# Weighted value rows of two graph-attention layers: formed once beside the projections and fetched per head, in place of per head on GpSimd

## The chip, the cores and the metric

The kernel runs on one core of a Trainium2 chip. The metric is the device time of one execution in microseconds (us). TensorE multiplies matrices, VectorE and ScalarE work on tiles element by element, GpSimd can do the same, SyncE issues most of the transfers. In the rows of the profile they are PE (PEld for its weight loads), DVE, ACT, POOL and SP.

## The reference

Four residual layers on `x` (2048 rows of 512) with one 2048 x 2048 adjacency `adj` of zeros and ones. Two of the layers are graph attentions, and the change touches only these. Cut to what matters:

```python
seq = (x @ W_seq).reshape(N, H, DH)                   # layer 0: H = 16 heads of 32; layer 3: 8 heads of 64
scores = score1[:, :, None] + score2[:, None, :]      # one number per row plus one per column, per head
scores = leaky_relu(scores, 0.2), masked where adj is 0
attn = softmax(scores, axis=-1)
hidden = einsum('hij,jhd->ihd', attn, seq)
```

## The kernel before

An attention weight is the exponential of a leaky ReLU of s1[i] + s2[j]. Its exponential is one of two products of a row factor and a column factor, by the sign of the sum. So the kernel never forms the 2048 x 2048 weights: it forms a mask of zeros and ones (is the sum positive, and is there an edge) and multiplies it with **weighted value rows**, the value rows times exp(s2) for the one sign and times exp(0.2 s2) for the other ("sides"). A column of ones rides along for the softmax's denominator. To keep precision in 16-bit matmuls, each weighted row is split into terms: layer 0 into 2 float16 terms, a high one and the rest times 2048; layer 3 into 3 bfloat16 terms.

**Projections** (`build_projection`, once for each attention). 16 tiles of 128 rows pass a pipeline whose stages lag each other by a fixed number of tiles; each engine's order is written by `staged_tiles`. For tile t: VectorE takes the layer norm's statistics (L138 to L147), GpSimd finishes its coefficients (L153, L164), ScalarE normalises (L170), TensorE transposes (L414), ScalarE copies out (L336), TensorE multiplies with the weights (L424) and the score weights (L429), VectorE takes the values and scores out of PSUM (L364 to L369). GpSimd sums squares of the values (L305, L308) for a range check, in layer 3 also the values themselves (L314). Behind the last tile VectorE clips the scores and bounds their range (L380 to L407), while ScalarE forms all exponentials (L344, L345). During the first projection, GpSimd's queue loads the transposed adjacency.

**Attention** (`build_attention`). For each head, columns are worked through in chunks: layer 0 has 2 chunks of 1024 for each of 16 heads, layer 3 has 4 chunks of 512 for each of 8 heads, so 32 chunks in both. For a chunk, SyncE's queue broadcasts a row of s1 (L592). Then come 4 blocks of masks: ScalarE forms the signs (L706, in layer 0 three of a block's four; the fourth is VectorE's, L724), VectorE combines them with the adjacency (L729; in layer 3 also the complement, L736), TensorE multiplies a block with the weighted rows (L796, L803). A block's buffer is free for the next chunk when TensorE has used it. After the second block of the next chunk VectorE takes the sums of a chunk out of PSUM ("evacuates": L753 and L756, or L749), and GpSimd finishes the rows: times the row factors (L652), sum of both sides (L656), reciprocal (L659), product (L663). The sums have two buffers, so VectorE's evacuation of chunk g waits until GpSimd has finished chunk g - 2.

GpSimd also makes the weighted rows of the next head in `make_parts` (L627 to L638), in 4 blocks of 4 row tiles for each head, interleaved by hand with `rows_out`: two blocks for each chunk in layer 0, one in layer 3. The four blocks of head 0 come first. In layer 0 a block is 5 instructions: weighted row, high term, rest, scaled rest, and a negated copy (`minus`) of one side.

## Time and profile before

| | |
|---|---|
| median of 3 runs | 2044.11 us (2043.91 to 2045.25) |
| span of the profiled execution | 2042.3 us; no time beside it is given for that execution, the median of the runs is 1.8 us above it |
| busy, share of the span | PE 77%, DVE 69%, POOL 65%, ACT 47% |
| first projection, first attention | about 2 to 105 us, 141 to 777 us |
| second projection, second attention | about 1335 to 1421 us, 1422 to 1941 us |

The span runs from the first to the last instruction. The shares are means over stages with different limits; the two attentions together fill more than half of the span and must be read by themselves.

### The profile page before, as it was taken

Reading aid. Unit: us, or ns where it says so; the run is one execution under the profiler, and the core shown is the slowest. Engines: PE = TensorE matmul, PEld = TensorE weight load, DVE = VectorE, ACT = ScalarE, POOL = GpSimd, SP = SyncE. Lnnn points to the kernel's source line nnn. Section 1 sums busy time; section 2 is a strip of 40 time slices with the busy share of each in tenths; the row PEclk is TensorE's granted clock in tenths of the full one; section 3 lists DMA queues with packets and bytes.
Section 4 is the critical chain, followed back from the end, with each engine's and each line's share of the span. In section 5 each row is a group of like instructions: output and inputs, shape, how many; then the busy total and the mean of one; then the engine's idle time right before and its main releaser. Section 6 shows DMA issues by size and latency. Waiting matters only on the chain. (4 is left out here: it accounts for less than half of the span.)

```text
span 2042.3 us, 41626 instructions
## 1 busy us (share of the span) xinstructions
PE 1570.5 (77%) x15478; PEld 1183.7 (58%) x15478; DVE 1402.1 (69%) x1438; ACT 953.9 (47%) x1315; POOL 1322.2 (65%) x1070
## 2 busy tenths in 40 slices
PE   7938666766676676779966989987678777787878
PEld 4518666766676673334432434454677777777766
DVE  4379878777787874746653232133899999999874
ACT  2218665666576553711113110123566666666543
POOL 4679988888888883424431000068999999998423
PEclk9969888888888888989987999998799999999989
DMA  9201100000000002334440012200000000000033
GB/s 225 58 21 33 33 23 32 23 33 22 33 33 23 33 12 83 107 140 155 144 143 22 0 42 80 70 6 13 11 17 22 17 17 17 22 17 17 11 94 103
DMA packets 40236, 102.35 MB, mean 50 GB/s; under 512 B 4448, under 2 KB 5344, under 8 KB 37984
## 3 DMA queue, kind: packets, MB, share of 16 engines
q1 hardware_dynamic: 34384, 70.66, 10.9%
q0 software_dynamic: 5696, 29.36, 4.8%
q8 instruction: 128, 2.10, 0.4%
q14 instruction: 28, 0.23, 0.0%
HBM read 91.23 MB, written 17.17 MB: 53 GB/s over the span
## 5 line engine op out<-in xcount | busy, mean ns | idle before, releaser
L796 PE MATMUL att_ps_sums<-att_parts,all_sym_or_hidden 128*128 128x132 f16 (+1 forms) x6144 | 825.5, 244 | 319.8 <-POOL att_minus L638 147.0
L796 PEld LDWEIGHTS att_ps_sums<-att_parts,all_sym_or_hidden 128*128 128x128 bf16 x6144 | 621.9, 106 | 353.1 <-issue 206.6
L706 ACT ACTIVATE all_sym_or_hidden<-att_s_wide,keep_step_bias 128x1024 bf16<-128x1024 f32 x384 | 406.4, 1137 | 254.2 <-PE att_ps_sums L803 209.9
L729 DVE TENSOR_TENSOR all_sym_or_hidden<-all_sym_or_hidden,all_adj_t 128x3072 bf16<-128x3072 bf16 (+1 forms) x256 | 484.2, 1891 | 6.9 <-ACT all_sym_or_hidden L706 6.9
L803 PE MATMUL att_ps_sums<-att_minus,all_adj_t 128*128 128x66 f16 x4096 | 432.2, 206 | 0.0
L706 ACT ACTIVATE all_sym_or_hidden<-all_lonely_wide,keep_step_bias 128x512 bf16<-128x512 f32 x512 | 327.5, 711 | 180.2 <-PE att_ps_sums L803 171.7
L803 PEld LDWEIGHTS att_ps_sums<-att_minus,all_adj_t 128*128 128x128 bf16 x4096 | 398.6, 105 | 0.0
L803 PE MATMUL att_ps_sums<-att_parts,all_sym_or_hidden 128*128 128x195 bf16 x2048 | 390.0, 259 | 0.0
L736 DVE TENSOR_TENSOR all_sym_or_hidden<-all_adj_t,all_sym_or_hidden 128x2048 bf16<-128x2048 bf16 x128 | 227.8, 1780 | 4.4
L803 PEld LDWEIGHTS att_ps_sums<-att_parts,all_sym_or_hidden 128*128 128x128 bf16 x2048 | 209.4, 102 | 2.4
L724 DVE SCALAR_TENSOR_TENSOR all_sym_or_hidden<-att_s_wide,keep_neg_s,all_adj_t 128x1024 bf16<-128x1024 f32 x128 | 196.7, 1537 | 8.6 <-ACT all_sym_or_hidden L706 8.6
L298 POOL MEMSET keep_values<- 128x256 f32 (+1 forms) x2 | 0.9, 439 | 242.4 <-POOLq L1404 242.1
L652 POOL TENSOR_TENSOR att_sums<-att_sums,keep_row_exps 128x528 f32<-128x528 f32 (+1 forms) x64 | 135.4, 2116 | 28.0 <-DVE att_sums L749 27.7
L627 POOL TENSOR_TENSOR att_weighted<-keep_values,keep_exp_s 128x264 f32 (+3 forms) x96 | 123.4, 1285 | 14.9 <-POOL att_minus L638 9.1
L1104 PE MATMUL norm_prod_hi<-gcn_h_parts,all_sym_or_hidden 128*128 128x512 f16 x256 | 98.8, 386 | 34.1 <-PEq L1291 34.1
L628 POOL TENSOR_TENSOR att_parts<-keep_values,keep_exp_s 128x264 f16 (+3 forms) x96 | 123.5, 1286 | 0.0
L659 POOL TENSOR_TENSOR att_sums<-att_sums,all_neg_one 128x8 f32<-128x8 f32 (+1 forms) x64 | 110.9, 1732 | 11.7 <-POOL att_sums L656 11.7
L753 DVE TENSOR_SCALAR att_sums<-att_ps_sums 128x528 f32<-128x528 f32 x32 | 22.6, 707 | 133.9 <-POOL all_sym_or_hidden L663 130.8
L1104 PE MATMUL lin_prod_hi<-gcn_h_parts,all_adj_t 128*128 128x512 f16 x256 | 98.0, 383 | 20.2 <-DMA lin_bias<-in_b 20.2
L1104 PE MATMUL second_prod_hi<-gcn_z_parts,all_adj_t 128*128 128x512 f16 x256 | 99.8, 390 | 7.4 <-PEq L1355 4.1
L1104 PE MATMUL second_prod_lo<-gcn_z_parts,all_adj_t 128*128 128x512 f16 x256 | 99.7, 389 | 0.0
L1104 PE MATMUL norm_prod_lo<-gcn_h_parts,all_sym_or_hidden 128*128 128x512 f16 x256 | 98.7, 386 | 0.0
(172 smaller groups left out, 2530.5 us busy)
## 6 DMA issues: line engine op xcount, KB each, us to landing
att_s_wide<-s_rows SPq DMA_DIRECT2D x32, 512.0 KB, 3.9
lin_adj_rows<-in_adj POOLq DMA_DIRECT2D x16, 1024.0 KB, 5.1
all_adj_t<-in_adj_t POOLq DMA_DIRECT2D x4, 2048.0 KB, 32.5
all_lonely_wide<-s_rows SPq DMA_DIRECT2D x32, 256.0 KB, 3.2
all_sym_or_hidden<-in_x SPq DMA_DIRECT2D x16, 256.0 KB, 7.5
out_x<-in_x SPq DMA_DIRECT2D x16, 256.0 KB, 2.8
after_l<-out_x SPq DMA_DIRECT2D x16, 256.0 KB, 2.8
lin_x<-after_l SPq DMA_DIRECT2D x16, 256.0 KB, 2.8
```

What stands on the lines that cost most here:

```text
L627: nc.gpsimd.tensor_tensor(weighted[:], v_rows, exps, ALU.mult)
L628: link(nc.gpsimd.tensor_tensor(part(0), v_rows, exps, ALU.mult))
L652: nc.gpsimd.tensor_tensor(x, x, row_exps[:, its, :, bass.ds(head, 1)] .broadcast_to([P, IT, 2, c1]), ALU.mult).then_inc(row_step, 1)
L659: nc.gpsimd.tensor_tensor(x[:, :, 1, 0:1], x[:, :, 0, dh:dh + 1], neg_one[:].unsqueeze(1).broadcast_to([P, IT, 1]), ALU.pow).then_inc(row_ ...
L706: op = nc.scalar.activation(mask[b][:, q, :], s1_wide[k % 2][:], ACT.Relu, bias=step_bias[:, j, bass.ds(head, 1)], scale=STEP_SCALE)
L724: nc.vector.scalar_tensor_tensor(out=mask[b][:, q, :], in0=s1_wide[k % 2][:], scalar=keep["neg_s2"][:, j, bass.ds(head, 1)], in1=adj_t[:, ...
L729: nc.vector.tensor_tensor(mask[b][:, 0:q, :], mask[b][:, 0:q, :], adj_t[:, b * JB:b * JB + q, cols], ALU.min).then_inc(mask_made, 1)
L736: nc.vector.tensor_tensor(other[b], adj_t[:, b * JB:(b + 1) * JB, c * CW:(c + 1) * CW], mask[b], ALU.subtract).then_inc(other_made, 1)
L753: nc.vector.tensor_scalar(sums[k % 2], by_term[:, :, :, 1, :], 1.0 / LO_SCALE, None, ALU.mult).then_inc(lo_out, 1)
L796: nc.tensor.matmul(out[:, 0:width], mask[b][:, q, it * P:(it + 1) * P], parts[u][:, j, 0:width], start=(opens_bank and q == 0), stop=(j == ...
L803: mm = nc.tensor.matmul(out[:, side:2 * side], rest_of, b_terms, start=False, stop=(j == T - 1), skip_group_check=True)
L1104: mm = self.nc.tensor.matmul(out[par][:], self.matrix[:, j, bass.ts(t, P)], self.parts[:, j, n, :], start=(j == 0), stop=(j == T - 1))
```

## The change

The weighted rows of all heads are formed tile by tile in the projections, by VectorE and ScalarE, directly behind the tile's values. Each tile is stored in a DRAM scratch (`parts0`, `parts3`), ordered by head. In the attention, SyncE's queue fetches the rows of the next head during the present one, with one transfer for each head into one of two buffers. `make_parts` is gone, and GpSimd only finishes rows. The negated copy is a third group of columns of the same buffer. The clip of the scores moves into the copy out of PSUM, the exponentials become two small instructions for each tile. Some semaphores of the first attention's output stage are cleared one stage later. The diff, cut to its core:

```diff
@@ build_projection
+                def store_parts(t, pair, par):
+                    sp.wait_ge(parts_made, t + 1)
+                    sp.dma_start(parts_dram[t], part_tile[par].rearrange("p h c -> p (h c)"))\
+                        .then_inc(part_stored[par], 16)
...
+                               store=store_parts, store_lag=8)
...
+                for par in range(2):
+                    sp.wait_ge(part_stored[par], 16 * (T // 2))
...
-                staged_tiles(act, (0, normed), (1, transposed_out), (4, rows_copy))
+                def exps(t, pair, par):
+                    act.wait_ge(values_out, t + 3)
+                    consts["settle"](act)
+                    nc.scalar.activation(exp_s2[:, t, :, 0], s12[:, t, heads:], ACT.Exp)
+                    nc.scalar.activation(exp_s2[:, t, :, 1], s12[:, t, heads:], ACT.Exp,
+                                         scale=SLOPE).then_inc(tile_exps, 1)
+
+                def high(t, pair, par):
+                    act.wait_ge(weighed, t + 1)
+                    if later(t):
+                        act.wait_ge(part_stored[par], 16 * pair)
+                    nc.scalar.activation(term(par, 0), by_side(par), ACT.Copy,
+                                         scale=1.0 if terms == 3 else 1.0 / LO_SCALE).then_inc(high_made, 1)
+
+                def middle(t, pair, par):
+                    act.wait_ge(rest_made, t + 1)
+                    nc.scalar.copy(term(par, 1), by_side(par)).then_inc(middle_made, 1)
+
+                staged_tiles(act, (0, normed), (1, transposed_out), (4, rows_copy), (3, high),
+                             *([(4, middle)] if terms == 3 else []), (2, exps))
...
+                def weigh(t, pair, par):
+                    dve.wait_ge(tile_exps, t + 1)
...
+                    if terms == 3:
...
+                        nc.vector.tensor_tensor(by_side(par), v_rows, exps, ALU.mult).then_inc(weighed, 1)
+                    else:
...
+                        for s in range(2):
+                            op = nc.vector.scalar_tensor_tensor(out=by_side(par)[:, :, s, :], in0=v_rows[:, :, s, :],
+                                                                scalar=LO_SCALE, in1=exps[:, :, s, :],
+                                                                op0=ALU.mult, op1=ALU.mult)
+                        op.then_inc(weighed, 1)
+
+                def low_of_two(t, pair, par):
+                    dve.wait_ge(high_made, t + 1)
+                    for s in range(2):
+                        op = nc.vector.scalar_tensor_tensor(out=term(par, 1)[:, :, s, :], in0=term(par, 0)[:, :, s, :],
+                                                            scalar=-LO_SCALE, in1=by_side(par)[:, :, s, :],
+                                                            op0=ALU.mult, op1=ALU.add)
+                    op.then_inc(low_made, 1)
+                    dve.wait_ge(low_made, t + 1)
+                    consts["settle"](dve)
+                    nc.vector.tensor_scalar(part_tile[par][:, :, 2 * cols:3 * cols], part_tile[par][:, :, cols:2 * cols],
+                                            -1.0, None, ALU.mult).then_inc(parts_made, 1)
+
+                def rest_of_three(t, pair, par):
+                    dve.wait_ge(high_made, t + 1)
+                    nc.vector.tensor_tensor(by_side(par), by_side(par), term(par, 0), ALU.subtract).then_inc(rest_made, 1)
+
+                def low_of_three(t, pair, par):
+                    dve.wait_ge(middle_made, t + 1)
+                    nc.vector.tensor_tensor(term(par, 2), by_side(par), term(par, 1),
+                                            ALU.subtract).then_inc(parts_made, 1)
...
-                staged_tiles(dve, (0, stats), (1, weights_by_head), (2, out))
+                staged_tiles(dve, (0, stats), (1, weights_by_head), (2, out),
+                             *([(5, low_of_three), (4, rest_of_three)] if terms == 3 else [(4, low_of_two)]), (3, weigh))
@@ build_attention
+                        if c == 1 and not (last and head_in_pair == 1):
+                            load_parts(2 * pair + head_in_pair + 1, 1 - head_in_pair, first and head_in_pair == 0)
+
+                def load_parts(head, u, fresh):
+                    if not fresh:
+
+                        sp.wait_ge(masks_used, NB * NCH * (head - 1))
+                    sp.dma_start(parts[u][:], parts_dram[:, :, bass.ds(head * wide_row, wide_row)]
+                                 .rearrange("t p c -> p t c")).then_inc(parts_loaded[u], 16)
+
+                load_parts(0, 0, True)
...
-                            if c == 0:
-                                pe.wait_ge(parts_ready, NB * (2 * pair + u) + b + 1)
+                            if c == 0 and b == 0:
+                                pe.wait_ge(parts_loaded[u], 16 * (pair + 1))
```

A row of `parts0` is 198 float16 numbers (396 bytes) for each row tile, partition and head, one of `parts3` 390 bfloat16 numbers (780 bytes).

On SyncE's queue the start of the first attention looked like this before: only the broadcasts of s1.

```order
L592 DMA att_s_wide<-s_rows 128x1024 x2
L592 DMA att_s_wide<-s_rows 128x1024 [waits att0_mask_made] x2
L578 UNCONDITIONAL_BRANCH
L578 ISA
L592 ISA [waits att0_mask_made]
L592 DMA att_s_wide<-s_rows 128x1024
```

Now the rows of head 0 stand ahead of the first broadcast, and the rows of each later head behind the broadcast for the second chunk of the head before it, with a wait for TensorE (L694 is `load_parts`).

```order
L694 DMA att_parts<-parts 128x16x198
L684 DMA att_s_wide<-s_rows 128x1024 x2
L694 DMA att_parts<-parts 128x16x198
L684 DMA att_s_wide<-s_rows 128x1024 [waits att0_mask_made] x2
L694 DMA att_parts<-parts 128x16x198 [waits att0_masks_used]
```

The first broadcast has moved behind one fetch, and the queue has gained a transfer for each head.

On VectorE, one tile of the first projection's loop ended before with these rows, the values and scores out of PSUM (the statistics of the same step stand ahead of them).

```order
L364 ISA [waits proj0_projected]
L364 COPY keep_values<-proj_ps_v 128x16x32
L368 COPY proj_s_tile<-proj_ps_s 128x32 [waits proj0_rows_turned]
L369 ISA
L369 COPY proj_s<-proj_ps_s 128x32
L87 REGISTER_ALU
```

Now the same step goes on with `low_of_two` of the tile two steps back (L449, L455) and `weigh` of the one before (L441).

```order
L421 ISA [waits proj0_projected]
L421 COPY keep_values<-proj_ps_v 128x16x32
L424 REGISTER_ALU
L425 COPY proj_s_tile<-proj_ps_s 128x32 [waits proj0_rows_turned]
L426 ISA
L426 TENSOR_SCALAR proj_s<-proj_ps_s 128x32
L447 ISA
L449 SCALAR_TENSOR_TENSOR all_sym_or_hidden<-all_sym_or_hidden 128x16x33 [waits proj0_high_made]
L449 SCALAR_TENSOR_TENSOR all_sym_or_hidden<-all_sym_or_hidden 128x16x33
L455 TENSOR_SCALAR all_sym_or_hidden<-all_sym_or_hidden 128x16x66 [waits proj0_low_made]
L430 REGISTER_ALU
L441 ISA [waits proj0_low_made,proj0_tile_exps]
```

Between the values of one tile and the statistics of the next stand now five more instructions (the two of L441 follow the last row shown), with waits for ScalarE.

On ScalarE the same loop had three instructions for a tile before, L170, L336 and L340. Now `high` (L393) and the two exponentials (L385, L386) stand behind them, ahead of the next tile's L170.

```order
L170 ACTIVATE proj_h<-all_sym_or_hidden,proj_ln_shift,proj_ln_rstd 128x512
L375 ISA
L376 COPY proj_ht<-proj_ps_t 128x512 [waits proj0_h_transposed]
L379 ISA
L380 ISA [waits proj0_rows_turned]
L380 COPY all_sym_or_hidden<-proj_ps_r 32x128
L390 REGISTER_ALU
L392 REGISTER_ALU [waits proj0_weighed]
L393 ACTIVATE proj_part_tile<-all_sym_or_hidden 128x16x2x33 [waits proj0_part_stored1]
L383 REGISTER_ALU
L385 ISA [waits proj0_values_out]
L385 ACTIVATE keep_exp_s<-proj_s 128x16
```

ScalarE's queue has gained a wait for VectorE's last instruction of the step and one for a store.

## Rows read from the trace of the kernel before

**Rows 1.** Busy time by stretch: first attention, second, first projection, second.

```profile
core 0: us, PE busy (x) PEld busy (x) DVE busy (x) ACT busy (x) POOL busy (x), PEclk, DMA share, GB/s
170.41:760.25 589.84, 411.36 (x7652) 399.61 (x7653) 458.01 (x302) 379.86 (x360) 528.24 (x414) 0.85 0.08 28
1461.45:1885.11 423.66, 333.76 (x3486) 314.37 (x3485) 419.92 (x271) 279.12 (x436) 396.72 (x244) 0.95 0.06 18
30.00:98.00 68.00, 68.00 (x299) 40.92 (x298) 24.75 (x90) 18.24 (x39) 41.16 (x52) 1.00 0.51 115
1345.00:1405.00 60.00, 60.00 (x266) 36.22 (x265) 22.22 (x85) 18.52 (x38) 53.17 (x63) 1.00 0.00 0
```

**Rows 2.** VectorE's timeline, first attention: first evacuation, and the last beat but one.

```profile
170.41 0.69 DVE L753 TENSOR_SCALAR att_sums<-att_ps_sums 128x528 f32<-128x528 f32 x1
...
760.25 0.71 DVE L753 TENSOR_SCALAR att_sums<-att_ps_sums 128x528 f32<-128x528 f32 x1 [4.52 <-POOL all_sym_or_hidden L663]
760.99 0.71 DVE L756 TENSOR_TENSOR att_sums<-att_ps_sums,att_sums 128x528 f32<-128x528 f32 x1
761.62 1.48 DVE L724 SCALAR_TENSOR_TENSOR all_sym_or_hidden<-att_s_wide,keep_neg_s,all_adj_t 128x1024 bf16<-128x1024 f32 x1
763.02 1.75 DVE L729 TENSOR_TENSOR all_sym_or_hidden<-all_sym_or_hidden,all_adj_t 128x3072 bf16<-128x3072 bf16 x1
764.69 1.27 DVE L724 SCALAR_TENSOR_TENSOR all_sym_or_hidden<-att_s_wide,keep_neg_s,all_adj_t 128x1024 bf16<-128x1024 f32 x1
765.89 2.17 DVE L729 TENSOR_TENSOR all_sym_or_hidden<-all_sym_or_hidden,all_adj_t 128x3072 bf16<-128x3072 bf16 x1
```

**Rows 3.** GpSimd's timeline, end of the first attention: one chunk's rows, undisturbed.

```profile
772.78 1.09 POOL L652 TENSOR_TENSOR att_sums<-att_sums,keep_row_exps 128x528 f32<-128x528 f32 x1 [0.31 <-DVE att_sums L756]
774.04 0.64 POOL L656 TENSOR_TENSOR att_sums<-att_sums 128x264 f32<-128x264 f32 x1 [0.18 <-POOL att_sums L652]
774.86 1.66 POOL L659 TENSOR_TENSOR att_sums<-att_sums,all_neg_one 128x8 f32<-128x8 f32 x1 [0.18 <-POOL att_sums L656]
776.70 0.62 POOL L663 TENSOR_TENSOR all_sym_or_hidden<-att_sums 128x256 f32<-128x256 f32 x1 [0.18 <-POOL att_sums L659]
```

**Rows 4.** VectorE's timeline, second attention: evacuations of chunks 0, 27 and 30.

```profile
1461.45 0.97 DVE L749 TENSOR_REDUCE att_sums<-att_ps_sums 128x260 f32<-128x780 f32 x1 [9.05 <-PE att_ps_sums L803]
...
1885.11 1.83 DVE L749 TENSOR_REDUCE att_sums<-att_ps_sums 128x260 f32<-128x780 f32 x2
...
1923.97 1.84 DVE L749 TENSOR_REDUCE att_sums<-att_ps_sums 128x260 f32<-128x780 f32 x2
```

**Rows 5.** Timeline at the start of the second attention: ScalarE's first masks, GpSimd's last part of head 0.

```profile
1425.42 9.91 ACT L706 ACTIVATE all_sym_or_hidden<-all_lonely_wide,keep_step_bias 128x512 bf16<-128x512 f32 x16 [8.49 <-DMA all_lonely_wide<-s_rows]
...
1454.66 1.13 POOL L632 TENSOR_TENSOR att_parts<-att_rest,att_parts 128x520 bf16<-128x520 f32 x1 [0.18 <-POOL att_parts L631]
```

**Rows 6.** Timeline of one tile of the first projection, engine by engine.

```profile
80.37 0.69 DVE L138 BATCH_NORM_STATS2 proj_ln_stats<-all_sym_or_hidden 128x6 f32 x1
...
82.68 0.81 ACT L170 ACTIVATE proj_h<-all_sym_or_hidden,proj_ln_shift,proj_ln_rstd 128x512 f32 x1 [3.46 <-POOL proj_ln_shift L164]
83.40 0.56 ACT L336 COPY proj_ht<-proj_ps_t 128x512 f32<-128x512 f32 x1
...
84.62 1.88 PE L424 MATMUL proj_ps_v<-proj0w_w,proj_ht 128*128 128x512 f32 x4
...
84.34 0.69 DVE L364 COPY keep_values<-proj_ps_v 128x512 f32 x1 [2.69 <-PE proj_ps_s L429]
...
89.17 0.69 DVE L364 COPY keep_values<-proj_ps_v 128x512 f32 x1 [2.76 <-PE proj_ps_s L429]
```

**Rows 7.** Prices: groups by line, and transfers (line, count, KB each, us to landing).

```profile
L706 ACT ACTIVATE all_sym_or_hidden<-att_s_wide,keep_step_bias 128x1024 bf16<-128x1024 f32 x384 | 406.4, 1137 | 254.2 <-PE att_ps_sums L803 209.9 <-DMA att_s_wide<-s_rows 44.2
...
792.74 0.43 DVE L1055 TENSOR_SCALAR out_low<-out_y 128x512 f32<-128x512 f32 x1
...
all_adj_t<-in_adj_t POOLq DMA_DIRECT2D x4, 2048.0 KB, 32.5
all_sym_or_hidden<-in_x SPq DMA_DIRECT2D x16, 256.0 KB, 7.5
```

151 lines of the change are left out of this document (70 added, 81 removed).

## The prediction

> **What bounds the kernel now.** I read busy time by stretch first, then the timeline of the engine with the least idle time in each stretch, then what ended its waits.
>
> In the first attention GpSimd is busy for 528 of 590 us, VectorE for 458, TensorE for 411, ScalarE for 380 [rows 1]. The evacuations (L753) give the beat of the chunks: 30 beats from 170.41 to 760.25, 19.66 us each. VectorE's row at 760.25 shows who sets it: it stood idle for 4.52 us until GpSimd's L663, the last instruction of an older chunk's rows [rows 2]. Over the stretch VectorE idles for 589.84 - 458.01 = 131.8 us. GpSimd makes two blocks of weighted rows and finishes one chunk's rows in each beat, so it bounds this attention.
>
> In the second attention VectorE is busy for 420 of 424 us [rows 1], with a beat of (1885.11 - 1461.45) / 27 = 15.69 us [rows 4]. VectorE is the bound, but it isn't undisturbed: the last head is a test that the kernel makes by itself. There GpSimd has no more weighted rows to make, and the beat is (1923.97 - 1885.11) / 3 = 12.95 us [rows 4], with the same VectorE instructions. So GpSimd's making of rows costs VectorE 2.74 us a chunk, though no VectorE instruction waits for it by semaphore.
>
> In both projections TensorE is busy without a gap (68.00 of 68, 60.00 of 60) [rows 1]; a tile takes 89.17 - 84.34 = 4.83 us [rows 6], and VectorE and ScalarE have room.
>
> **First attention.** `make_parts` goes, so GpSimd keeps some 4 us of work a chunk [rows 3] and drops out as the bound. Next is VectorE. Its beat is worked out from the last beat but one, where GpSimd had rows to finish and none to make [rows 2], by starts: evacuation 1.37 (760.25 to 761.62), L724 1.40, L729 1.67, L724 1.20, L729 2.17 (to its end). The shorter of each pair gives an undisturbed beat of 1.37 + 4 x (1.20 + 1.67) = 12.85; what the row finishing cost is 0.20 + 0.50 = 0.70, so 13.55. In the changed kernel more of it falls on masks: L652 (1.09 alone [rows 3]) no longer runs beside the evacuation, but beside the masks behind it. I add 0.45, near half of it, and take **14.0**. Bounds: 12.85 if the row finishing cost nothing, 458.01 / 30 = 15.27 if VectorE were as slow as now.
>
> The other engines allow it: ScalarE is busy for 379.86 / 30 = 12.7 us a beat, TensorE for 411.36 / 30 = 13.7 at a mean granted clock of 0.85, which is 11.7 at the full one [rows 1]. Thirty beats: 30 x 14.0 - 589.84 = -170. The start: head 0's rows now come by a fetch of 16 x 128 pieces of 396 bytes, 811 KB, ahead of the first broadcast of s1. The trace has no such transfer. The slowest row, 2048 KB in 32.5 us [rows 7], would make it 13 us by bytes; nothing, if the transfers ran side by side. I take +3 for the broadcast; ScalarE's first masks then come later, VectorE's are no longer disturbed, so the first evacuation moves by +1 (0 to +10). Sum **-169**, bounds -207 to -122.
>
> At one point of this a rule bears. The Trainium skill, "SBUF — State Buffer", section "Who interferes with whom", says that a VectorE instruction with two SBUF inputs and a GpSimd instruction that reads SBUF exclude each other, the later one waiting for the whole of the earlier. Taken at its word for all four row instructions it makes the third rival below. The disturbed rows agree with the direction (L729 1.67 alone, 2.17 beside L663), not with a full addition.
>
> **Later fetches** cost nothing if they land in time. One is issued when TensorE has finished the head before last, and is needed a head later: 28 us in the first attention, 52 in the second (1.6 MB). The broadcast for the next chunk is queued behind its wait, but its own wait, for VectorE's masks of the chunk before, ends later. At 13 and 26 us by the slowest row both fit.
>
> **Second attention.** All beats become those of the last head: 27 x (12.95 - 15.69) = -74. The start: head 0's rows are ready at 1455.8 now, and TensorE waits for them block by block, so the first evacuation is at 1461.45 [rows 4, 5]. Then the fetch and the broadcast put ScalarE's first masks from 1425.4 to some 1430; four of sixteen take 2.5 us, VectorE needs six blocks until the evacuation, of at most (12.95 - 1.83) / 4 = 2.78 each, less while there are no rows to finish. At 2.78 that is 1449; I take 1450, -11 (-17 to 0). Sum **-85**.
>
> **First projection.** VectorE gains four scalar_tensor_tensor of 528 numbers for a tile (L756 with 528 took 0.71, 0.63 to the next start [rows 2]: 0.65 each) and a negation of 1056 (L1055: 0.43 for 512 [rows 7]; 0.43 to 0.9, I take 0.6, and 0.15 for the wait on its own result). That is 3.35 beside the present 24.75 us in 68, 1.75 a tile: 5.1, over TensorE's 4.83. But the waits make a longer loop, since VectorE's and ScalarE's orders are fixed. Count from the end of VectorE's step s, when the statistics of tile s+1 start: L170 comes 2.31 behind them, L336 0.72 later and takes 0.56 [rows 6]. TensorE can project tile s then (ScalarE copies it out behind L170 of tile s+1), and VectorE gets the values 89.17 - 84.62 = 4.55 behind its start: 8.25 with 0.1 for the signal. This is in VectorE's step s+2, which goes on with the copies (0.9), `low_of_two` (2.05) and `weigh` (1.3). So two steps take 12.5, **6.25 a tile**. Three tiles at the start and one at the end run at TensorE's pace, so 12 x 1.42 = +17. Behind the last tile's values the pipeline has to drain, which nothing hides: 2.05 + 1.3 for the tiles before, wait for ScalarE's `high` (1056 numbers, L706 takes 1.14 for 1024 [rows 7]) 1.2, then 2.05, 1.3, 1.2, 2.05, in sum +11. While the adjacency is loading (DMA busy 0.51 of 30 to 98 us [rows 1], x tiles take 7.5 us to land [rows 7]), a store can hold up `high` two tiles later: +3. Sum **+31**, from +10 (5.1 a tile, drain half hidden) to +55.
>
> **Second projection.** Three tensor_tensor of 1040 numbers, 1.25 each (twice L756's slope), and on ScalarE `high`, `middle` and two small exponentials, 2.65, ahead of the next L170, which so comes 2.85 behind the step's end instead of 2.31. Two steps: 2.85 + 0.72 + 0.56 + 0.1 + 4.55 + 0.9 + 3.75 = 13.4, 6.7 a tile, 12 x 1.9 = +23. The drain is longer, as `middle` stands behind the next `high` on ScalarE: some +14. Sum **+37** (+15 to +60). What goes with `make_parts` is clipping and the large exponentials, under 1 us each.
>
> **Sum.** 2042.3 - 169 - 85 + 31 + 37 = 1856; with the 1.8 us between span and median, **1858 us**.
>
> **Rivals.**
>
> *The projections hide most of it.* If the loop's waits overlap better and VectorE's 5.1 us set the tile, with half the drain, the projections cost 22 instead of 68: 1812. For it: both engines have much idle time there. Against: the fixed order above.
>
> *TensorE's clock in the projections.* If the new pauses lower the granted clock, TensorE's 4.83 doubles to 9.7 a tile: 12 x 3.4 + 12 x 3.0 = +77, 1935. For it: in the first attention, where VectorE's waits of 4.5 us hold up its masks too, the mean is 0.85 [rows 1, 2]. Against: 0.95 in the second, where pauses are short [rows 1].
>
> *Row finishing blocks VectorE in full.* All four instructions of rows 3, 4.01 us, are added to the undisturbed beat: 16.86, +86, 1944. The page named above says so. Against: the beat of rows 2, with one chunk's finishing in it, was lengthened by 0.7, and the last head in rows 4 holds 12.95.
>
> *TensorE becomes the bound in the attentions.* At a mean clock of 0.75 a chunk takes 11.7 / 0.75 = 15.6 in the first and (333.76 / 27) x 0.95 / 0.75 = 15.7 in the second: 30 x 1.6 + 27 x 2.7 = +121, 1979. For it: it is at 0.85 now. Against: shorter pauses than now.
>
> *The other side: fetches too late.* If a fetch takes longer than a head, heads last as long as a fetch. In the first attention the kernel gets slower than before from 28 + 186 / 15 = 40 us a fetch, at 50 us it is 15 x 22 = 330 more than forecast, 2188. For it: pieces of 396 bytes are shorter than any large transfer here has. Against: 811 KB at the slowest rate is 13 us. The Trainium skill, "DMA: Bandwidth & Descriptors", section "Specifications", wants at least 512 bytes for the full rate; no run here shows by how much the rate falls.
>
> **How the numbers follow.** Forecast 0.70, own range 1820 to 1900 (0.8 us on a beat is 24, 20 from the projections, 10 from the starts). Hidden projections 0.12, clock in the projections 0.06, full blocking 0.04, TensorE as the bound 0.05, late fetches 0.03. Forecast and hidden projections make 0.82, so the range goes from below 1812 to the forecast's upper end with some of the unknown costs: 1805 to 1915. A measurement tells 0.2% (4 us) from no change. All cases but the last are faster: 0.96; within 4 us 0.01; slower 0.03.
>
> **What would show it.** Right: VectorE busy for over 95% of both attentions, beats of 13.5 to 14.5 and about 12.95, no wait for GpSimd at the evacuation; a tile of about 6.2 and 6.7 in the projections, TensorE waiting for ScalarE's copy, and over 10 us between the last tile's values and the range check. Wrong: TensorE waiting for a fetch at a head's first block; a granted clock under 0.8 in the attentions; a beat over 15 with VectorE's masks as long as now.

## Result and profile after

The changed kernel takes **1917.03 us** (median of 4 runs, 1913.22 to 1919.3) beside 2044.68 us of the kernel before on the same chip (median of 4, 2043.91 to 2045.36): ratio 0.9375, 95% interval 0.9361 to 0.9389. The prediction said 1858 us, with a range of 1805 to 1915. The direction was right; some 60 us of the forecast gain of 186 did not come.

The profiled execution of the changed kernel spans 1917.7 us, where the prediction's sum gave a span of 1856. Busy time by stretch, with the columns of [rows 1]: the first projection and the second from the first tile's values-out (`out`, now L421) to the last tile's, and the attentions from the first evacuation to the thirtieth after it, in the second 0.9 us less.

```profile
core 0: us, PE busy (x) PEld busy (x) DVE busy (x) ACT busy (x) POOL busy (x), PEclk, DMA share, GB/s
23.26:134.35 111.09, 90.41 (x311) 50.79 (x311) 81.67 (x165) 38.99 (x87) 48.95 (x57) 0.83 0.61 179
217.57:657.03 439.46, 384.06 (x7698) 376.01 (x7695) 434.64 (x302) 379.12 (x363) 229.28 (x120) 0.94 0.23 63
1241.09:1356.57 115.48, 88.49 (x311) 50.34 (x309) 95.48 (x137) 47.87 (x95) 89.00 (x71) 0.85 0.20 83
1408.55:1797.60 389.05, 344.08 (x3855) 332.23 (x3853) 384.39 (x300) 308.30 (x482) 169.32 (x120) 0.99 0.16 46
```

In both attentions VectorE is now busy for 99% of the time, as forecast, and the beats are 439.46 / 30 = 14.65 us (forecast 14.0) and (389.05 + 0.9) / 30 = 13.0 (forecast 12.95). In the projections no engine is busy throughout, and TensorE, which had no gap in [rows 1], runs at a mean granted clock of 0.83 and 0.85 (1.00 is its upper level). A tile takes 111.09 / 15 = 7.4 and 115.48 / 15 = 7.7 us there. Here is where the span differs from the forecast:

| part | forecast, us | measured, us | missed by |
|---|---|---|---|
| first projection, 15 tiles from values-out to values-out (74.7 before) | 74.7 + 17 + 3 = 94.7 | 111.1 | 16.4 |
| first attention, 30 beats | 420 | 439.5 | 19.5 |
| second projection, 15 tiles (71.8 before) | 71.8 + 23 = 94.8 | 115.5 | 20.7 |
| drains, starts, second attention, rest | | | about 5 |

The first attention, VectorE's timeline: one mask operation of the beat before, then the first half of a beat. The evacuation is L800 and L803, each pair of L771 and L776 makes one block of masks, as L724 and L729 did in [rows 2].

```profile
402.18 2.17 DVE L776 TENSOR_TENSOR all_sym_or_hidden<-all_sym_or_hidden,all_adj_t 128x3072 bf16<-128x3072 bf16 x1
...
407.14 0.70 DVE L800 TENSOR_SCALAR att_sums<-att_ps_sums 128x528 f32<-128x528 f32 x1
407.87 0.71 DVE L803 TENSOR_TENSOR att_sums<-att_ps_sums,att_sums 128x528 f32<-128x528 f32 x1
408.50 1.27 DVE L771 SCALAR_TENSOR_TENSOR all_sym_or_hidden<-att_s_wide,keep_neg_s,all_adj_t 128x1024 bf16<-128x1024 f32 x1
409.69 2.64 DVE L776 TENSOR_TENSOR all_sym_or_hidden<-all_sym_or_hidden,all_adj_t 128x3072 bf16<-128x3072 bf16 x1
412.26 1.67 DVE L771 SCALAR_TENSOR_TENSOR all_sym_or_hidden<-att_s_wide,keep_neg_s,all_adj_t 128x1024 bf16<-128x1024 f32 x1
413.85 1.75 DVE L776 TENSOR_TENSOR all_sym_or_hidden<-all_sym_or_hidden,all_adj_t 128x3072 bf16<-128x3072 bf16 x1
```

GpSimd's timeline beside it; the first row is the last operation on the rows of the chunk before.

```profile
401.17 1.57 POOL L725 TENSOR_TENSOR all_sym_or_hidden<-att_sums 128x256 f32 x1 [0.27 <-POOL att_sums L721]
408.84 1.88 POOL L714 TENSOR_TENSOR att_sums<-att_sums,keep_row_exps 128x528 f32<-128x528 f32 x1 [6.10 <-DVE att_sums L803]
410.90 1.95 POOL L718 TENSOR_TENSOR att_sums<-att_sums 128x264 f32<-128x264 f32 x1 [0.18 <-POOL att_sums L714]
413.03 2.42 POOL L721 TENSOR_TENSOR att_sums<-att_sums,all_neg_one 128x8 f32<-128x8 f32 x1 [0.18 <-POOL att_sums L718]
```

The two tables interlock. GpSimd's multiplication (L714, 1.09 alone [rows 3]) starts at 408.84 while VectorE is in its L771; it ends at 410.72, as if it had begun when that L771 was over. VectorE's L776 behind it takes 2.64 in place of 1.75 and ends at 412.33. Then GpSimd's addition (L718, 0.64 alone) lasts until 412.85, and the mask operation that stands beside its end takes 1.67 in place of 1.27. By these times each waits for the other's running instruction. GpSimd has 6.10 us of idle time in the beat and still costs VectorE time.

A tile of the second projection where the pace is bad: timeline of all engines, ScalarE's wait first.

```profile
1297.76 1.08 ACT L393 ACTIVATE all_sym_or_hidden<-proj_weighted 128x1040 bf16<-128x1040 f32 x1 [5.57 <-DMA parts<-all_sym_or_hidden]
1298.75 1.05 ACT L398 CAST proj_part_tile<-proj_weighted 128x1040 bf16<-128x1040 f32 x1
...
1299.91 0.80 ACT L170 ACTIVATE proj_h<-all_sym_or_hidden,proj_ln_shift,proj_ln_rstd 128x512 f32 x1
1300.00 1.98 POOL L345 TENSOR_TENSOR all_sym_or_hidden<-keep_values 128x512 f32 x1 [0.27 <-DVE proj_s L426]
...
1300.76 1.11 PE L509 MATMUL proj_ps_t<-all_ident,proj_h 128*128 128x128 f32 x4 [4.14 <-ACT proj_h L170]
1301.00 2.08 DVE L460 TENSOR_TENSOR proj_weighted<-proj_weighted,all_sym_or_hidden 128x1040 f32<-128x1040 f32 x1
...
1302.06 2.14 POOL L348 TENSOR_TENSOR all_sym_or_hidden<-all_sym_or_hidden 128x512 f32<-128x512 f32 x1
...
1303.00 2.30 DVE L436 TENSOR_TENSOR proj_weighted<-keep_values,keep_exp_s 128x1040 f32 x1
```

Three things can be read here that the sum for this projection had left out: ScalarE's `high` (L393) waits 5.57 us for a store, VectorE's 1040-wide operations take 2.08 and 2.30 us beside GpSimd's sums of squares (priced at 1.25), and TensorE's transposition (L509) takes 1.11 us behind a gap of 4.14, where tiles without a gap before them take 0.64 to 0.66.

The fetches are as harmless as forecast (transfers, KB each, us to landing), far from the 28 and 52 us that a head has:

```profile
att_parts<-parts SPq DMA_DIRECT2D x16, 792.0 KB, 5.2
att_parts<-parts SPq DMA_DIRECT2D x8, 1560.0 KB, 8.3
```

### The profile page after: what moved, and what is told of

Same layout as the page of the kernel before. It is cut to its first block and busy times, and to the rows that moved or that the text cites. A ratio compares the mean times of both kernels' runs of the same rounds, so it can differ in the third digit from the quotient of the medians.

```text
span 1917.7 us, 41041 instructions
## 1 busy us (share of the span) xinstructions
PE 1545.1 (81%) x15476; PEld 1155.2 (60%) x15478; DVE 1433.8 (75%) x1564; ACT 1004.1 (52%) x1423; POOL 745.5 (39%) x590
## 5 line engine op out<-in xcount | busy, mean ns | idle before, releaser
L843 PE MATMUL att_ps_sums<-att_parts,all_sym_or_hidden 128*128 128x132 f16 (+1 forms) x6144 | 772.1, 235 | 144.8 <-DVE all_sym_or_hidden L776 78.0
L843 PEld LDWEIGHTS att_ps_sums<-att_parts,all_sym_or_hidden 128*128 128x128 bf16 x6144 | 596.7, 101 | 165.6 <-DVE all_sym_or_hidden L776 86.2
L776 DVE TENSOR_TENSOR all_sym_or_hidden<-all_sym_or_hidden,all_adj_t 128x3072 bf16<-128x3072 bf16 (+1 forms) x256 | 444.8, 1738 | 14.2 <-ACT all_sym_or_hidden L753 14.1
L851 PE MATMUL att_ps_sums<-att_parts,all_adj_t 128*128 128x66 f16 x4096 | 405.9, 199 | 0.0
L851 PEld LDWEIGHTS att_ps_sums<-att_parts,all_adj_t 128*128 128x128 bf16 x4096 | 389.2, 101 | 0.0
L753 ACT ACTIVATE all_sym_or_hidden<-all_lonely_wide,keep_step_bias 128x512 bf16<-128x512 f32 x512 | 327.3, 710 | 94.5 <-PE att_ps_sums L851 80.8
L851 PE MATMUL att_ps_sums<-att_parts,all_sym_or_hidden 128*128 128x195 bf16 x2048 | 364.3, 250 | 0.0
L714 POOL TENSOR_TENSOR att_sums<-att_sums,keep_row_exps 128x528 f32<-128x528 f32 (+1 forms) x64 | 116.8, 1825 | 482.1 <-DVE att_sums L796 254.1
L851 PEld LDWEIGHTS att_ps_sums<-att_parts,all_sym_or_hidden 128*128 128x128 bf16 x2048 | 201.0, 98 | 0.3
L771 DVE SCALAR_TENSOR_TENSOR all_sym_or_hidden<-att_s_wide,keep_neg_s,all_adj_t 128x1024 bf16<-128x1024 f32 x128 | 176.6, 1380 | 16.3 <-ACT all_sym_or_hidden L753 15.9
L783 DVE TENSOR_TENSOR all_sym_or_hidden<-all_adj_t,all_sym_or_hidden 128x2048 bf16<-128x2048 bf16 x128 | 179.9, 1405 | 4.4
L721 POOL TENSOR_TENSOR att_sums<-att_sums,all_neg_one 128x8 f32<-128x8 f32 (+1 forms) x64 | 133.0, 2078 | 11.4 <-POOL att_sums L718 11.4
L718 POOL TENSOR_TENSOR att_sums<-att_sums 128x264 f32<-128x264 f32 (+1 forms) x64 | 105.3, 1646 | 11.4 <-POOL att_sums L714 11.4
L1153 PE MATMUL lin_prod_lo<-gcn_h_parts,all_adj_t 128*128 128x512 f16 x256 | 98.1, 383 | 0.0
L519 PE MATMUL proj_ps_v<-proj0w_w,proj_ht 128*128 128x512 f32 x128 | 74.4, 736 | 4.7 <-ACT proj_ht L376 3.2
```

The source lines that it names most:

```text
L519: nc.tensor.matmul(ps_v[par][:], ht[par][:, k, :], w[:, k, :], start=(k == 0), stop=(k == KT - 1))
L714: nc.gpsimd.tensor_tensor(x, x, row_exps[:, its, :, bass.ds(head, 1)] .broadcast_to([P, IT, 2, c1]), ALU.mult).then_inc(row_step, 1)
L718: nc.gpsimd.tensor_tensor(x[:, :, 0, :], x[:, :, 0, :], x[:, :, 1, :], ALU.add).then_inc(row_step, 1)
L721: nc.gpsimd.tensor_tensor(x[:, :, 1, 0:1], x[:, :, 0, dh:dh + 1], neg_one[:].unsqueeze(1).broadcast_to([P, IT, 1]), ALU.pow).then_inc(row_ ...
L753: op = nc.scalar.activation(mask[b][:, q, :], s1_wide[k % 2][:], ACT.Relu, bias=step_bias[:, j, bass.ds(head, 1)], scale=STEP_SCALE)
L771: nc.vector.scalar_tensor_tensor(out=mask[b][:, q, :], in0=s1_wide[k % 2][:], scalar=keep["neg_s2"][:, j, bass.ds(head, 1)], in1=adj_t[:, ...
```

## Experiments

All start from the changed kernel (1917 us; loops of the projections 111.1 and 115.5 us, beats of 14.54 and 12.98 us in nearly every chunk, with a few longer ones at turns of the program's loop). A "loop" of a projection is its 15 tiles from values-out to values-out; a "steady" beat is the middle one of the stage's beats. Loops and beats are those of each run's profiled execution; totals are medians. The first projection's loop differs between executions of the same code: the seven kernels that leave it alone show 106.7 to 111.2 us; the five that leave the second alone show 115.4 to 117.3. Smaller effects than these spreads are not told apart by loops.

**e1_no_squares: GpSimd's sums out of the projections.**

```diff
-stages = [(0, lambda t, pair, par: ln.pool(pool, t, par)), (3, square)]
+stages = [(0, lambda t, pair, par: ln.pool(pool, t, par))]
...
-    stages.append((3, add_values))
...
-dve.wait_ge(square_step, 2 * T + 1)
+dve.wait_ge(square_step, 1)
```

> Leaves out GpSimd's sums of squares in both projections (so the range check looks at the scores alone) and, in layer 3, its sum of the value rows (so the mean that lonely rows get is zero). GpSimd keeps only the two tiny operations of the layer norm in the loops. Theory A, that VectorE's new operations are slowed by GpSimd reading SBUF beside them: the pair of low terms of layer 0 falls from 2.0 to 2.2 us to 1.33, the 1040-wide subtractions of layer 3 from 2.0 to 2.3 us to about 1.25; by one low pair and one weighing in each loop over two tiles, the loop of layer 0 (111.0 us from the first values-out to the last) falls by 8 to 15 us and that of layer 3 (115.5 us) by 20 to 35 us; the total is 1870 to 1890 us. Theory B, that TensorE's lower clock sets the loops: the pairs may shorten, but the loops stay at 108 to 111 and 112 to 116 us and the total within 8 us of 1917. Theory C, that the fixed order of the work sets them, so that whatever shortens the chain from one values-out to the second next counts half a tile: the loops follow VectorE's saving, as in A.

(Lonely rows are those without an edge.) 1895.52 us; loops 101.8 and 106.7 us, granted clock 0.90 and 0.87. A's ranges were missed by the total (1870 to 1890) and by layer 3's loop (20 to 35 us off). VectorE's weighing in layer 3 (mean of 14) fell from 1976 to 1234 ns, the negation in layer 0 from 787 to 435. In the changed kernel and here:

```profile
L436 DVE TENSOR_TENSOR proj_weighted<-keep_values,keep_exp_s 128x1040 f32 (+1 forms) x14 | 27.7, 1976 | 0.0
L435 DVE TENSOR_TENSOR proj_weighted<-keep_values,keep_exp_s 128x1040 f32 (+1 forms) x14 | 17.3, 1234 | 0.0
```

Contention is a cause (A, by way of C: VectorE's busy time fell by 16.1 us in layer 0, the loop by 9.3), but in layer 3 the loop fell by only 8.8 us where VectorE was 24 us less busy, and it is not the whole miss. ScalarE's waits by what ended them show what came next in layer 3:

```profile
ACT proj_part_tile L392 <- DMA parts<-proj_part_tile: 33.1, 6, 6.4
ACT all_sym_or_hidden L392 <- DMA parts<-all_sym_or_hidden: 24.3, 7, 4.4
```

**e2_warm: TensorE kept at work.**

```diff
 mm.then_inc(projected, 1)
+for _ in range(24):
+    nc.tensor.matmul(ps_t[par][:, 0, :], consts["ones_bf16"][:], consts["ones_bf16"][:], start=True, stop=True)
```

> Adds 24 matmuls of 128 columns in bf16 behind each projection of a tile, into a PSUM place that nothing reads, so that TensorE works on while it would wait for the next normalised tile. Theory B, that the lower clock costs the loops what the prediction missed: the granted clock of the two loops rises from 0.85 to 0.95 or more, project and scores take 4.5 us in nearly each tile instead of 4.5 to 6.8, and the loops fall by about 11 us (layer 0) and 6 us (layer 3), half of the 22.6 and 12 us of lengthened projections, since one projection lies in each loop over two tiles; total about 1900 us. Theory A, contention with GpSimd alone: the clock rises but the loops stay at 111 and 115 us; total 1917. If the added work of 1.3 us itself delays the next turn, the loops grow by up to 1.3 us a tile, 20 us each.

1932.79 us; loops 105.6 and 111.5 us, clock 0.98 and 0.97. The clock rose as meant, and the second loop came 4 us under its spread, net of the time that the added matmuls take themselves; the first is 1 us under its own, so the effect there is not settled. The total rose mainly because the first attention, which was not touched, took 15.28 us a beat: every fourth beat, at the turn of the program's loop, lasted 17 to 18.5 us, with VectorE no busier. TensorE's waits there, 212 to 670 us:

```profile
PE att_ps_sums L854 <- issue: 16.8, 7, 2.9
PE att_ps_sums L846 <- issue: 8.7, 3, 3.0
```

For 25.5 us it waited for nothing that the profile shows. The same is seen in e10, e15 and e17, which have the added matmuls too; why is open. Longer turns do not need them: e11, which has none, shows turns of up to 15.9 us over a steady beat of 12.81.

**e3_order: other order of the projections' steps.**

```diff
-staged_tiles(act, (0, normed), (1, transposed_out), (4, rows_copy), (3, high),
-             *([(4, middle)] if terms == 3 else []), (2, exps))
+staged_tiles(act, (1, transposed_out), (0, normed), (4, rows_copy),
+             *([(4, middle), (2, exps), (3, high)] if terms == 3 else [(2, exps), (4, high)]))
...
-staged_tiles(dve, (0, stats), (1, weights_by_head), (2, out),
-             *([(5, low_of_three), (4, rest_of_three)] if terms == 3 else [(4, low_of_two)]), (3, weigh))
+staged_tiles(dve, (5, low_of_three if terms == 3 else low_of_two), (0, stats), (1, weights_by_head),
+             (2, out), *([(4, rest_of_three)] if terms == 3 else []), (3, weigh))
...
-staged_tiles(pe, (0, turn), (3, score_rows), (1, project))
+staged_tiles(pe, (1, project), (0, turn), (3, score_rows))
```

> Only the order of the steps is changed in the projections: TensorE projects tile t-1 before it turns tile t, ScalarE copies the turned tile before it normalises the next and makes layer 0's high terms one tile later, VectorE makes the last terms of a part first. Nothing is left out. Theory C, that the order ties each projection to the normalised tile behind it, so that a loop over two tiles holds VectorE's work, the layer norm, the turn and one projection in a row (about 13 us): with the tie gone VectorE or TensorE alone sets the pace, 6.0 to 6.6 us a tile; the loop of layer 0 falls from 111.0 to 92 to 100 us, that of layer 3 from 115.5 to 92 to 105; total 1885 to 1900 us. Theories A and B without the tie: the pace is set by contention or by the clock in any order, the loops stay within 5 us, total 1907 to 1917.

1896.05 us; loops 104.1 and 104.6 us. The second loop's time lies in the expected range, the first's does not. The chain over two tiles is real; with it loosened, contention is what keeps the loops from falling further (e5).

**e4_no_mult: one of four row operations gone.**

```diff
-nc.gpsimd.tensor_tensor(x, x, row_exps[:, its, :, bass.ds(head, 1)]
-                        .broadcast_to([P, IT, 2, c1]), ALU.mult).then_inc(row_step, 1)
-pool.wait_ge(row_step, 3 * g + 1)
-settle(pool)
-nc.gpsimd.tensor_tensor(x[:, :, 0, :], x[:, :, 0, :], x[:, :, 1, :], ALU.add).then_inc(row_step, 1)
+nc.gpsimd.tensor_tensor(x[:, :, 0, :], x[:, :, 0, :], x[:, :, 1, :], ALU.add).then_inc(row_step, 2)
```

> Leaves out one of GpSimd's four operations on a finished chunk of rows, the multiplication by the row exponentials (1.88 us on GpSimd, 528 wide, in layer 0; 1.81 us in layer 3), so that the rows are weighted wrongly. GpSimd idles 6 us of each beat already. Theory A, that the beat of the attention in layer 0 missed its forecast because GpSimd's operations on rows slow VectorE's mask operations beside them: the 3072-wide minimum that falls beside it goes from 2.64 us towards 2.2 us, one or two others shorten too, the beat falls from 14.65 to 13.9 to 14.2 us (15 to 22 us in 30 chunks); in layer 3, where TensorE sets the pace, nothing changes; total about 1895 to 1902 us. Rival, that the long minimum has another cause (DMA writes of the row scores, ScalarE's masks): the beat stays at 14.5 to 14.7 and the total at 1917.

1868.29 us. The steady beat of the first attention went from 14.54 to 13.65, so the multiplication costs VectorE 0.89 us of the 1.09 that it takes alone. From one evacuation (L796) to the next, no mask operation takes 2.64 any more:

```profile
397.03 0.69 DVE L796 TENSOR_SCALAR att_sums<-att_ps_sums 128x528 f32<-128x528 f32 x1
...
399.57 2.21 DVE L772 TENSOR_TENSOR all_sym_or_hidden<-all_sym_or_hidden,all_adj_t 128x3072 bf16<-128x3072 bf16 x1
...
410.67 0.69 DVE L796 TENSOR_SCALAR att_sums<-att_ps_sums 128x528 f32<-128x528 f32 x1
```

The rival is out. One part of the expectation was wrong, and the total fell below its range by it: the second attention gained as well (12.98 to 12.11 us), so TensorE does not bound it.

**e5_order_no_squares: e3 and e1 together.**

> Both edits at once in the projections: the new order of e3_order, and GpSimd's sums of squares and of value rows left out as in e1_no_squares (same parts of the result missing). Theory, that two things stand in each other's way, a chain over two tiles that ties VectorE, ScalarE and TensorE together, and GpSimd's slowing of VectorE within it: with both gone TensorE's own work of 5.5 us a tile (0.7 + 0.3 + 4.5) sets the pace, VectorE has 4.4 to 4.8 a tile; both loops 84 to 90 us (111 and 115.5 in the changed kernel), granted clock 0.95 or more, total 1860 to 1873. Rival, that the two edits remove the same waits: the loops stay near 100, total 1880 to 1895.

1862.03 us. Layer 3's loop went to 84.9 us with 5.7 us in every tile and a clock of 1.00: TensorE's pace, as expected (5.1 us of its own work and nearly 0.6 of waiting for ScalarE's copy). Layer 0's went to 94.5, not 84 to 90; there VectorE waits 16.3 us for ScalarE's `high`, which this order puts behind the exponentials and a tile later.

**e6_ratio: half the multiplication.**

```diff
-nc.scalar.activation(row_exps[:, :, 1, :], clipped[:, :, 1, :], ACT.Exp,
+nc.scalar.activation(row_exps[:, :, 1, :], s12[:, :, 0:heads], ACT.Exp,
...
-nc.gpsimd.tensor_tensor(x, x, row_exps[:, its, :, bass.ds(head, 1)].broadcast_to([P, IT, 2, c1]), ALU.mult)
+nc.gpsimd.tensor_tensor(x[:, :, 1, :], x[:, :, 1, :], row_exps[:, its, 1, bass.ds(head, 1)].broadcast_to([P, IT, c1]), ALU.mult)
```

> GpSimd multiplies half as many numbers for each chunk of rows: the second half by the ratio of the two row exponentials, which the final division allows; nothing is left out. In layer 0 264 numbers instead of 528 (1.88 us to about 1.0), in layer 3 260 instead of 520. Theory, that each microsecond of GpSimd's operations on rows costs VectorE about half of it (e4_no_mult: 1.88 us gone, 0.90 us off the beat; 1.81 gone, 0.79 off): the beats fall to 14.1 to 14.25 and 12.45 to 12.6 us, 11 to 14 us in each attention, total 1890 to 1897. Rival, that each GpSimd instruction costs a fixed piece however long it is: the beats stay at 14.5 and 12.9, total 1913 to 1918.

1888.81 us, steady beats 14.09 and 12.54: half the numbers, half the price (0.45 of 0.89, 0.44 of 0.86).

**e8_three_direct: a mask from VectorE to ScalarE.**

```diff
-used += attention(0, 16, keep, s12, parts, None, 2, [], [3, 7, 11, 15])
+used += attention(0, 16, keep, s12, parts, None, 2, [], [3, 7, 11])
```

> In layer 0 VectorE makes three of the sixteen masks of a chunk by itself (1.27 us each) instead of four, ScalarE thirteen instead of twelve; nothing is left out. Theory, that VectorE alone sets the beat of 14.54: it loses 1.27 and gains a third of 1.75 in the longer minimum, about -0.7, and ScalarE's 13 x 1.05 = 13.6 still fits: beat 13.8 to 14.1, total 1896 to 1906. Rival, that ScalarE, which waits for TensorE's release of a mask 2 us a beat, becomes the bound: beat 15 or more, total 1930 or more.

1899.91 us, steady beat 13.87, mean 14.04: VectorE was the bound.

**e9_scalar: on e3, negation and squaring on ScalarE.**

```diff
-nc.gpsimd.tensor_tensor(value_squares.rearrange("p (h d) -> p h d", h=heads), v, v, ALU.mult)...
+nc.scalar.mul(part_tile[par][:, :, 2 * cols:3 * cols], part_tile[par][:, :, cols:2 * cols], -1.0)...
+nc.scalar.activation(value_squares..., values[:, t, :, 0:dh], ACT.Square)...
...
-nc.vector.tensor_scalar(part_tile[par][:, :, 2 * cols:3 * cols], part_tile[par][:, :, cols:2 * cols], -1.0, ...)
```

> On top of the order of e3_order, the negation of layer 0's low terms moves from VectorE to ScalarE (0.43 to 1.26 us and a wait of 0.15 a tile), and in both layers the squaring moves from GpSimd to ScalarE (1.4 to 1.5 us a tile on GpSimd); nothing is left out. Theory, that VectorE with what GpSimd adds to it sets the pace once the order is loosened: layer 0's loop falls from 104.1 (e3_order) to 90 to 97, layer 3's from 104.6 to 96 to 102, total 1875 to 1888. Rival, that TensorE's chain by way of ScalarE sets it: ScalarE now has 2 us more a tile ahead of the copies, the loops stay at 103 to 108, total 1894 to 1900.

1887.85 us; loops 99.8 and 105.1 us. Half right: layer 0 gained 4.3 us on e3, less than expected; layer 3 nothing. GpSimd still runs the sum of value rows there, and with that moved out of the loop it falls by 10.7 us (e12).

**e10_quiet_warm: e1 and e2 together, the order untouched.**

> The changed kernel with its own order, GpSimd's sums of squares and value rows left out as in e1_no_squares, and the 24 added matmuls a tile of e2_warm. Theory, that the prediction's count of the chain over two tiles (12.5 and 13.4 us) was right for undisturbed instructions at the full clock, and that GpSimd's slowing and TensorE's lower clock make up what it missed: layer 0's loop comes down from 111 to 91 to 96 us (74.7 of before + 17 forecast = 91.7, with 3 more for stores), layer 3's from 115.5 to 94 to 99 us (71.8 + 23 = 94.8), granted clock 0.95 or more. Rival, that the chain itself is longer than counted: 98 us or more and 101 us or more. The total, with the longer beats that e2_warm's added code brought to the first attention, 1880 to 1905 us.

1913.29 us; loops 100.1 and 102.5 us, clock 0.97 and 0.98. The rival's numbers came, and the total lies above the expected range, but not for the rival's reason: ten of layer 0's fifteen tiles take 6.0 to 6.25 us (the prediction counted 6.25), and four take 6.8 to 9.9. In the even stretch at the end TensorE, with its added matmuls, has no gap, so that 6.1 us is its own pace (columns as above):

```profile
84.00:120.00 36.00, 36.00 (x266) 24.66 (x265) 27.02 (x68) 15.76 (x35) 3.69 (x10) 1.00 0.36 143
```

ScalarE's longest waits in layer 3 name another cause:

```profile
ACT all_sym_or_hidden L392 <- DMA parts<-all_sym_or_hidden: 24.7, 6, 5.4
ACT proj_part_tile L392 <- DMA parts<-proj_part_tile: 19.9, 6, 4.0
```

**e11_no_rows: no rows finished at all.**

```diff
-(the four GpSimd operations of rows_out)
+pool.sem_inc(chunk_done, 1)
```

> Leaves out all four of GpSimd's operations on finished rows in both attentions, so that no row is weighted, summed over its two halves, normalised or written. Theory, that VectorE's undisturbed beat in layer 0 is the 12.85 us that the prediction worked out from the shorter of paired rows, and that the 1.69 us above it are all GpSimd's: beat 12.8 to 13.1 us; in layer 3 four pairs of 1.2 to 1.25 us and two evacuations of 0.9 make 11.6 to 11.9 us; total 1830 to 1845. Rival, that part of the lengthening has another source (ScalarE's writes, the broadcasts): 13.3 us or more, and 12.1 or more in layer 3 as in e4_no_mult, total over 1850.

Steady beat 12.81 us. VectorE's timeline of a beat, with L758 and L763 for L771 and L776:

```profile
407.64 0.70 DVE L787 TENSOR_SCALAR att_sums<-att_ps_sums 128x528 f32<-128x528 f32 x1
408.37 0.71 DVE L790 TENSOR_TENSOR att_sums<-att_ps_sums,att_sums 128x528 f32<-128x528 f32 x1
409.00 1.27 DVE L758 SCALAR_TENSOR_TENSOR all_sym_or_hidden<-att_s_wide,keep_neg_s,all_adj_t 128x1024 bf16<-128x1024 f32 x1
410.19 1.75 DVE L763 TENSOR_TENSOR all_sym_or_hidden<-all_sym_or_hidden,all_adj_t 128x3072 bf16<-128x3072 bf16 x1
411.86 1.28 DVE L758 SCALAR_TENSOR_TENSOR all_sym_or_hidden<-att_s_wide,keep_neg_s,all_adj_t 128x1024 bf16<-128x1024 f32 x1
```

All masks are equal now: the undisturbed 12.85 of the prediction was right, and what a steady beat has above it is GpSimd's. (Every fourth beat, at a turn of the program's loop, is longer here too, up to 15.9 us, so that the mean is 13.28; with no rows to finish, that is not GpSimd's doing.) The total (6087.57 us) can't be used: with layer 0's rows unwritten the kernel takes its general attention in layer 3, so layer 3's beat was not measured.

**e14_low_early and e15_low_early_quiet: layer 3's last terms ahead of the statistics.**

```diff
 # as it reads for layer 3
-staged_tiles(dve, (0, stats), (1, weights_by_head), (2, out), (5, low_of_three), (4, rest_of_three), (3, weigh))
+staged_tiles(dve, (5, low_of_three), (0, stats), (1, weights_by_head), (2, out), (4, rest_of_three), (3, weigh))
```

> One edit, in layer 3's projection alone: VectorE makes the last terms of a part at the start of its step instead of behind the statistics and the copies, so that the store of that part starts some 2.2 us earlier in the step; nothing is left out and the orders of ScalarE and TensorE stay. Theory, that the waits for stores (16.7 us at three tiles in the changed kernel) are a part of layer 3's miss of their own: no or nearly no wait for a store is left, the loop falls from 115.5 to 107 to 112 us, total 1909 to 1914. Rival, that a store's end only hides another wait: the loop stays at 114 to 117, total 1916 to 1919.

> The same edit on top of e10_quiet_warm (GpSimd's sums left out, 24 added matmuls a tile). Theory, that stores are what was left of layer 3's miss there (ScalarE waited 44.6 us for them in twelve tiles, and the loop took 102.5 us where 94.8 was forecast): without them the loop goes to 92 to 96 us, nearly all tiles at 6.1 us, while layer 0's stays at about 100; total 1903 to 1909. Rival, that ScalarE's fixed order of high and middle terms ahead of the normalisation keeps it: 100 to 103 us, total 1911 to 1915.

1922.09 and 1921.51 us; loops 124.3 and 111.5. Both theory and rival missed. The store waits were all but gone; yet VectorE, ahead of its statistics, now waits for ScalarE's `middle` (L398), so the edit does not isolate the stores. VectorE's waits in e14_low_early:

```profile
DVE all_sym_or_hidden L464 <- ACT all_sym_or_hidden L398: 15.2, 7, 2.2
DVE proj_part_tile L464 <- ACT proj_part_tile L398: 13.6, 6, 2.4
```

**e16_no_store_wait and e17_no_store_wait_quiet: stores from another tile.**

```diff
-sp.dma_start(parts_dram[t], part_tile[par].rearrange("p h c -> p (h c)"))
+source = part_tile[par] if value_sum is None else store_source[:]
+sp.dma_start(parts_dram[t], source.rearrange("p h c -> p (h c)"))
...
-if later(t):
+if later(t) and value_sum is None:
     act.wait_ge(part_stored[par], 16 * pair)
```

> In layer 3's projection the stores send a tile of ones, set once, in place of the part just made, with the same size, number and time of issue, so that ScalarE need not wait for a store before it writes the next part; the rows that the attention then fetches are all ones. All orders stay. Theory, that the waits for stores (16.7 us at three tiles in the changed kernel) are a third cause of layer 3's miss: the loop falls from 115.5 to 106 to 112 us, total 1908 to 1914. Rival, that ScalarE would wait for VectorE's weighing there anyway: 114 to 117, total 1916 to 1919.

> The same edit on top of e10_quiet_warm (GpSimd's sums left out, 24 added matmuls a tile). Theory, that stores are what was left of layer 3's miss there (ScalarE waited 44.6 us for them, the loop took 102.5 us where 94.8 was forecast): the loop goes to 91 to 96 us with most tiles at 6.1 to 6.3 us; total 1900 to 1908. Rival, that the order of ScalarE's high and middle terms ahead of the normalisation keeps it: 100 to 103 us, total 1911 to 1915.

1914.7 us with the second loop at 115.1, and 1900.33 us with it at 92.6 us, tiles of 5.7 to 6.3. So in the changed kernel as it is the store waits cost nothing measurable (the rival): in e16's second loop ScalarE waits 63.1 us for VectorE's weighing where `high` begins, in place of 47.1 for the weighing and 16.7 for stores.

```profile
ACT all_sym_or_hidden L398 <- DVE proj_weighted L441: 35.8, 7, 5.5
ACT proj_part_tile L398 <- DVE proj_weighted L441: 27.3, 7, 4.7
```

With GpSimd's work and the clock out of the way the store waits cost 102.5 - 92.6 = 9.9 us. Busy time of e17's two loops, columns as above: in the second TensorE, with its added matmuls, has no gap, so its own 92.6 / 15 = 6.2 us a tile hides how short the chain is by itself.

```profile
23.95:122.83 98.88, 94.85 (x674) 64.83 (x673) 65.61 (x164) 38.97 (x87) 9.80 (x28) 0.97 0.69 202
1247.52:1340.15 92.63, 92.63 (x674) 62.90 (x672) 70.80 (x136) 48.13 (x95) 9.49 (x26) 1.00 0.26 104
```

**e12_all, e13_all_three, e18_sum_in_loop: what helped, together.**

```diff
 # e12_all: e9_scalar, e6_ratio, ScalarE's (4, high) ahead of (5, negate) and (2, exps) in layer 0, and
-stages.append((3, add_values))
 staged_tiles(pool, *stages)
+if value_sum is not None:
+    staged_tiles(pool, (0, add_values))
 # e13_all_three: and e8_three_direct; e18_sum_in_loop: add_values back in the loop
```

> Nothing left out: e9_scalar with ScalarE's high terms ahead of its exponentials in layer 0, layer 3's sum of value rows moved behind the loop of its projection, and e6_ratio in both attentions. Theory, that the savings add up because each comes from VectorE's own instructions or what GpSimd adds to them: loops 92 to 97 us and 88 to 95 us, beats 14.1 and 12.47 us, total 1838 to 1860. Rival, that with one cause gone the next sets the loops (ScalarE's 2 us more a tile, stores): loops of 99 and 104 as in e9_scalar, total 1862 to 1875.

> e12_all with three masks instead of four made by VectorE alone in layer 0, as in e8_three_direct. Theory, that VectorE keeps the beat until ScalarE's thirteen activations of 1.05 us take over: 13.5 to 13.8 us instead of 14.1, total 10 to 18 us below e12_all. Rival, that ScalarE at 13.65 us has no slack left for its waits on TensorE: 14.0 us or more, within 4 us of e12_all or slower.

> e13_all_three with layer 3's sums of value rows back inside the loop of its projection; nothing is left out. In e12_all and e13_all_three the sums ran on GpSimd until 1352 us, behind the range check at 1331, and the attention's first fetch left only at 1353.0, when every engine was done. Theory, that the move gave back what it gained: the loop goes from 95.3 back to 103 to 106 us, but from the range check to the first evacuation it takes 29 to 31 us instead of 48; total 1849 to 1858. Rival, that the attention's start needs those 48 us anyway: total 1868 to 1874.

1876.89, 1862.08 and 1852.01 us. e12's loops were as expected (95.5 and 94.4 us), but the total was not: its first fetch for the second attention left only when GpSimd's sums were done, 21.6 us behind the range check at 1331.4. The last of GpSimd's sums, and SyncE's queue behind it:

```profile
1350.71 1.28 POOL L350 TENSOR_TENSOR all_value_sum<-all_value_sum,keep_values 128x520 f32<-128x520 f32 x1 [0.33 <-POOL all_value_sum L350]
...
1353.01 0.41 SPq L700 DMA_DIRECT2D att_parts<-parts  x1
```

With the sums back in the loop (e18) that loop takes 105.1 us again, the attention's first evacuation comes 30.1 us behind the range check where e13 took 47.9, and the total is lower. e18_sum_in_loop leaves nothing out and beats both kernels: ratio 0.9063 to the kernel before (0.9047 to 0.9078), where the change alone has 0.9375. In e13's first attention ScalarE is busy for 406 of 414 us (VectorE for 400), so that the beat of 13.4 to 13.6 is now its own.

## Why the prediction missed

**First attention: a term mis-sized.** The step that failed is "what the row finishing cost is 0.20 + 0.50 = 0.70 ... I add 0.45". 12.85 was right (e11: 12.81), but the 1.15 on top measured 1.69 to 1.73: 30 x 0.54 = 16 us, and the rest of the 19.5 us are longer beats at the loop's turns. The 0.70 came from a beat of [rows 2] in which the multiplication ran beside the evacuation. Moved beside masks it cost most of its own length, 0.89 of 1.09 (e4), where 0.45 was added. In the rows above the addition cost 0.40 of its 0.64 (0.20 in the sum) and, at 402.18, where L776 takes 2.17, the final multiplication 0.42 of its 0.62 (0.50 in the sum). The 8-wide power L721 cost nothing: the L776 beside it took 1.75. Two figures of the working were off without weight: the 0.50 sets the length of an instruction, 2.17, against a distance of starts, 1.67 (length against length, 1.75, it is 0.42), and the lower bound of -207 is -204 by 30 x 12.85 - 589.84.

The Trainium skill, "SBUF — State Buffer", section "Who interferes with whom", says that a VectorE instruction with two SBUF inputs and a GpSimd instruction that reads SBUF exclude each other, the later one waiting for the whole of the earlier. The trace agrees in part: three of the four operations cost 0.89 + 0.40 + 0.42 = 1.71 us, 0.63 to 0.82 of the length that each has alone, and the fourth cost nothing. The third rival took all four (4.01 us) and so came out too long; with the three by [rows 3] it is 1.09 + 0.64 + 0.62 = 2.35, a beat of 15.2, and the measured 14.54 lies between it and the forecast.

**Second attention: right.** A steady beat of 12.98 for 12.95, because the last head of [rows 4] already held the same row finishing beside the same masks. That 0.86 us of it are one GpSimd instruction's, and that TensorE does not bound it, was shown only by e4.

**Fetches and starts: right.** No engine's wait in the attentions, from the first evacuation on, ends on a late fetch. From the last tile's values to the range check the first projection takes 9.8 us longer (forecast +11) and the second 15.8 (+14); from there to the first evacuation it is +1.3 us (forecast +1) and -11.2 (-11).

**Projections: the chain was no longer than counted, but priced too low.** The step that failed is the price of VectorE's part in "two steps take 12.5, 6.25 a tile" (and 13.4, 6.7), with "a store can hold up `high` two tiles later: +3". By the means of their lines `low_of_two`, priced at 2.05, took some 3.15 us in the changed kernel (2 x 1.10 + 0.80, and 0.15 for its wait) and 1.99 without GpSimd's sums (e1); the three 1040-wide operations of layer 3, priced at 3.75, took 5.5 and 3.7. With these sums left out and TensorE at the full clock most tiles take 6.1 us in layer 0 (e10), and with the store waits gone too 6.2 in layer 3 (e17). TensorE, with its added matmuls, has no gap in either, so the chain is not longer than counted; how much shorter it is by itself is not shown. Three things lengthen it in the changed kernel:

- *GpSimd's sums*, which the sum does not mention: 9.3 and 8.8 us of the loops (e1); in layer 0 it is 4.9 against the lowest of the seven loops, as 111.1 lies near the top of their spread.
- *TensorE's clock*: the rival had priced the lower of its levels, 1.2 in place of 2.4 GHz, for every tile (+77 us). The pauses did lower it, to a mean of 0.83 and 0.85, which costs about 4 us in layer 3 (e2; e1 to e10 gives 4.1, both net of the added matmuls' own time); in layer 0 it is not told apart from the spread.
- *Stores*: 9.9 us in layer 3 once the other two are gone (e10 to e17). In layer 0 ScalarE waits 15.7 us for three stores in e10, while the adjacency loads, and the loop stays about 5 us over the 94.7 of the forecast; that these are the cause there was not tried.

Taken away in this order the three bring layer 3's loop from 115.5 to 92.6 us (8.8, 4.1 and 9.9); 92.6 is 2.2 us shorter than forecast, which leaves the 20.7 missed. The shares hold for this order alone: with the other two still there, removing the store waits brings nothing (e16), because ScalarE then waits for VectorE's weighing at the same place.

**Signs and rivals.** Of the signs that the prediction named, VectorE's 99%, the beat of 12.98, the drains of over 10 us and evacuations that do not wait for GpSimd came. The first beat, 14.54, lies just outside 13.5 to 14.5, and tiles took 7.4 and 7.7 us in place of 6.2 and 6.7. TensorE waited less for ScalarE's copy (3.2 and 3.5 us in the two loops) than for its normalisation, L170, ahead of that copy (17.3 and 23.5). The rivals *hidden projections*, *TensorE as the bound* (clock 0.94 and 0.99 in the attentions) and *fetches too late* did not come.

## What to carry to other kernels

An engine with idle time still costs something if it shares a path with the bound: price GpSimd's wide operations, wherever they land beside VectorE instructions with two SBUF inputs, at up to their undisturbed length added to VectorE's beat (here 0.63 to 0.82 of it; the 8-wide power cost nothing), and ask beside which VectorE instruction each will land after the change. When a stage goes from one busy engine to a chain across engines, price the chain's links with everything else that runs there, and expect the next link (a clock, a store) behind each one that is removed, as in layer 3 here. Work moved out of a loop has to go where nothing waits for its engine: 16 sums that left a loop 10 us shorter held up the next stage by 18.

## What the hardware showed that was not expected

- What GpSimd costs VectorE could be read to a tenth of a microsecond: halving the width of one GpSimd instruction halved its price on VectorE (0.89 to 0.45 us, e6).
- A 1056-wide f16 negation on VectorE took 0.43 us without GpSimd's sums (e1) and up to 1.27 us with them.
- 24 more matmuls a tile in TensorE's program, in the projection before, came with 19 us of longer beats in the attention's loop (e2), with TensorE waiting 25.5 us for nothing that the profile shows; the cause is open.
- Fetches in pieces of 396 bytes, 792 KB, landed in 5.2 us, where the kernel before needed 32.5 us for 2048 KB of the adjacency [rows 7].
